# Where the sixteen state products of a batch are summed: TensorE in pairs, or GpSimd in one buffer

## The edit

For steps 32 to 63 GpSimd writes the first product of a batch (n = 0) into a new buffer `yacc` and adds each of the other fifteen to it, each through one of the two product buffers. TensorE adds `yacc` to Y once for each batch, at n = 15. The selector `sel` moves to another place in memory to make room for `yacc`.

```diff
-        sel = sc(NST, BF16)
+        yacc = v2(sc(ND * L), ND)
...
+        sel = mi(NST, BF16)
...
-            return s + 1 if s < PAIRED else PAIRED + (s + 1 - PAIRED) // 2
+            return s + 1 if s < PAIRED else PAIRED + (s + 1 - PAIRED) // NST
...
-                if s <= PAIRED or s % 2:
-                    wait(pool, prod_used, y_sums(s - 2))
-                else:
-                    pool.wait_ge(pair_done, (s - PAIRED) // 2)
-                pool.tensor_tensor(prod[s % 2], hst[s % 2], c_row(s), ALU.mult).then_inc(prod_done, 1)
-                if s >= PAIRED and s % 2:
+                n = s % NST
+                first = s >= PAIRED and n == 0
+                if s < PAIRED + 2 or first:
+                    wait(pool, prod_used, y_sums(s - 2) if s < PAIRED + 2 else y_sums(s - 1))
+                if s > PAIRED + 2 and n > 2:
+                    pool.wait_ge(acc_done, (NST - 1) * ((s - PAIRED) // NST) + n - 2)
+                place = yacc if first else prod[s % 2]
+                pool.tensor_tensor(place, hst[s % 2], c_row(s), ALU.mult).then_inc(prod_done, 1)
+                if s >= PAIRED and n:
                     pool.wait_ge(prod_done, s + 1)
-                    pool.tensor_tensor(prod[1], prod[0], prod[1], ALU.add).then_inc(pair_done, 1)
+                    if n > 1:
+                        pool.wait_ge(acc_done, (NST - 1) * ((s - PAIRED) // NST) + n - 1)
+                    pool.tensor_tensor(yacc, yacc, prod[s % 2], ALU.add).then_inc(acc_done, 1)
...
-                    pe.wait_ge(pair_done, (s - PAIRED) // 2 + 1)
-                mm(Y, ident[:, :], flat(prod[s % 2]), False, s % NST == NST - 1, skip_group_check=True
+                    pe.wait_ge(acc_done, (NST - 1) * ((s - PAIRED) // NST + 1))
+                mm(Y, ident[:, :], flat(prod[s % 2] if s < PAIRED else yacc), False, s % NST == NST - 1, skip_group_check=True
...
-                if 0 <= k - 2 < NS and (k - 2 < PAIRED or k % 2):
+                if 0 <= k - 2 < NS and (k - 2 < PAIRED or (k - 2) % NST == NST - 1):
                     y_add(k - 2)
```

More of the change, by code:

```diff
@@ L284, in flamingo_kernel @@
         dve_chain = sem("dve_chain")
-        b_rdy, dbu_done, da_rdy, pair_done = sem("b_rdy"), sem("dbu_done"), sem("da_rdy"), sem("pair_done")
+        b_rdy, dbu_done, da_rdy, acc_done = sem("b_rdy"), sem("dbu_done"), sem("da_rdy"), sem("acc_done")
         scan_done, prod_done, prod_used = sem("scan_done"), sem("prod_done"), sem("prod_used")
```

## What the kernel has to compute

```python
def step(state, inp):
    d, b, c, u = inp
    dA = jnp.exp(d[..., None] * A)
    state = state * dA + (d * u)[..., None] * b[:, None, :]
    y = jnp.einsum('bdn,bn->bd', state, c)      # n: 16 states
    return (state, y)
...
y = y + D[None, :, None] * x
y = y * silu(z)
```

## Baseline

| | us |
|---|---|
| median of 3 | 676.52 (676.13 to 676.9) |
| profiled execution | 677.53 |
| its span | 675.5 |
| TensorE busy | 541.0 (80%) |
| VectorE busy | 448.2 (66%) |
| ScalarE busy | 365.5 (54%) |
| GpSimd busy | 264.5 (39%) |

### Profiler output for the unedited kernel

One profiled execution on the slowest core, in us unless ns is written; L12 is line 12 of the kernel. 1 busy time (PEld: TensorE's weight loads), 2 busy tenths in 40 slices (PEclk: granted clock), 3 DMA queues, 4 the chain that ended last, 5 costly groups with the idle time before them and its releaser, 6 DMA issues. The chain is left out here.

```text
span 675.5 us, 10697 instructions
## 1 busy us (share of the span) xinstructions
PE 541.0 (80%) x2624; PEld 406.2 (60%) x2624; DVE 448.2 (66%) x1389; ACT 365.5 (54%) x992; POOL 264.5 (39%) x273
## 2 busy tenths in 40 slices
PE   4976687778999999999988889989830799999600
PEld 3432153445677887778866777877620588888500
DVE  3665977678777887777656574565360388888648
ACT  2688775645869667675635845655310354545300
POOL 1233545445544344433046027007117155655600
PEclk9786599999999999999989899999955699999955
DMA  7221567654522312101952019303093358897395
GB/s 241 66 67 35 171 187 206 178 159 160 172 83 94 94 72 59 59 2 56 310 168 67 1 46 355 108 1 109 26 291 112 99 167 233 275 293 238 103 362 203
DMA packets 88601, 96.72 MB, mean 143 GB/s; under 512 B 7234, under 2 KB 80602, under 8 KB 87530
## 3 DMA queue, kind: packets, MB, share of 16 engines
q1 hardware_dynamic: 77498, 75.66, 36.6%
q0 software_dynamic: 6144, 17.34, 7.0%
q10 hardware_dynamic: 4912, 3.17, 1.7%
HBM read 60.20 MB, written 35.78 MB: 142 GB/s over the span
## 5 line engine op out<-in xcount | busy, mean ns | idle before, releaser
L919 PE MATMUL ps<-big 128*128 128x256 f32 (+6 forms) x1800 | 441.7, 385 | 54.0 <-ACT big L821 18.8
L919 PEld LDWEIGHTS ps<-big 128*128 128x128 f32 (+2 forms) x1800 | 300.1, 182 | 155.5 <-issue 33.4
L573 POOL TENSOR_TENSOR big<-big 128x512 f32<-128x512 f32 x64 | 86.7, 1355 | 158.3 <-DVE big L1409 137.7
L606 POOL DMA_INDIRECT dispatched<-big x64 | 62.1, 970 | 79.9 <-DVE big L1599 44.7
L1517 DVE CUSTOM_DVE_ANT_0 big<-ps,big 128x256 f32<-128x256 f32 x128 | 49.1, 421 | 57.4 <-PE ps L919 54.7
L815 ACT ACTIVATE big<-big 128x256 f32<-128x256 f32 x128 | 57.9, 500 | 53.6 <-DVE big L1528 53.3
L630 POOL DMA_INDIRECT expert_out<-big x64 | 61.4, 959 | 56.0 <-issue 41.7
L804 ACT ACTIVATE big<-big 128x256 f32<-128x256 f32 x128 | 63.3, 499 | 2.0 <-DVE big L1517 1.7
L919 PE MATMUL ps<-big,ident 128*128 128x512 f32 x96 | 59.8, 710 | 0.4
L722 ACT ACTIVATE big<-big 128x255 f32<-128x255 f32 x128 | 56.9, 498 | 1.6 <-issue 0.8
L899 ACT ACTIVATE big<-ps 128x256 f32<-128x256 f32 x64 | 24.6, 384 | 49.4 <-PE ps L1261 49.1
(11 more groups left out here) (198 smaller groups left out, 639.1 us busy)
## 6 DMA issues: line engine op xcount, KB each, us to landing
dispatched<-initrec SPq DMA_DIRECT2D x8, 1092.0 KB, 8.9
big<-dispatched SPq DMA_DIRECT2D x32, 273.0 KB
big<-state_rows SPq DMA_DIRECT2D x16, 512.0 KB, 5.4
expert_out<-zeros SPq DMA_DIRECT2D x8, 1024.0 KB, 7.6
big<-in_L_ffn_w_gate SPq DMA_DIRECT2D x32, 256.0 KB, 5.0
big<-in_L_ffn_w_up SPq DMA_DIRECT2D x32, 256.0 KB, 5.3
big<-in_L_ffn_w_down SPq DMA_DIRECT2D x32, 256.0 KB, 5.3
big<-expert_out SPq DMA_DIRECT2D x3, 2048.0 KB, 12.5
```

Source lines behind the costliest of these rows:

```text
L573: pool.tensor_tensor(prod[s % 2], hst[s % 2], c_row(s), ALU.mult).then_inc(prod_done, 1)
L606: pool.indirect_dma_start(xg_dram, bass.IndirectOffsetOnAxis(loc[:, (2 * b + h) % 4, i:i + 1], 0), rec[:, (2 * b + h) % 4, :], None).then_ ...
L919: mm = lambda o, a, b, s, e, **k: pe.matmul(o, a, b, start=s, stop=e, **k)
```

## Measured

The kernel needs nearly the same time, 0.45% less.

The changed kernel took 673.58 us (median of 16 runs, 670.8 to 677.2), the kernel before 676.61 us (16 runs, 674.06 to 678.35). The ratio is 0.9955 with a 95% interval of 0.9940 to 0.9971, so 3.0 us were gained (2.0 to 4.1), where 10 were forecast. The profiled execution of the changed kernel has a span of 671.8 us.

The account below looks back on a forecast made before the run. The prediction took TensorE as the limit from roughly 180 to 330 us. From 676.5 us it subtracted 12.0 us of removed additions and added 2 us for waits, giving 666.5 us, range 663.5 to 671.

Parts of the forecast that it names:

- 12.0 us leave a saturated engine: Scan of batches 2 and 3 beside the attention heads: removing 14 TensorE additions of 0.86 us saves 12.0 us.
- No slowdown from sharing memory: Same stretch: VectorE's 0.42 us and 0.69 us work keeps its pace beside GpSimd additions, so no slowdown expected.
- 5.2 us of VectorE waits, most of it hidden: Four layer-norm roots behind new GpSimd additions: waits up to 1.3 us each, mostly hidden by TensorE's queue of ready work.
- allowance of 2 us: Same stretch: 2 us taken off the gain for delayed roots and for new waits from VectorE at 80% of a step.
- Nothing tied to a fixed time: Later stages: they depend on nothing tied to a fixed time, so the gain should reach the end.
- The rival: Norms and scan's buffers: all 17.8 us of added GpSimd work on the path against 12.0 saved, 682.3 us; slower 0.05.

Follow-up runs that it names:

- GpSimd's part alone: The kernel before with TensorE's sixteen additions kept and fourteen more 128x512 additions on GpSimd into an unread buffer: 680.34 us against 676.21 us, ratio 1.0067.

## Afterwards

### Why the prediction was wrong

The main cause of the small gain, 3.0 us for a forecast of 10, is twofold. The reckoning is for the stage in which the change acts, from about 161 to 313 us. TensorE's fourteen additions were worth 7.0 us there and not 12.0: with them taken away alone, and GpSimd's work as before, the stage shrank by 6.98 us. And GpSimd's fourteen new additions took 5.0 of these back, nearly all of it at four steps where VectorE normalizes: with the reciprocal root computed ahead of the addition at these steps, and the four additions cut short, the stage was 6.87 us shorter than before, against 1.96 us with the change as it was made.

- **"12.0 us leave a saturated engine"** is the step that failed first. The price of one addition, 0.86 us, was right: at the seven steps where it counted in full, the gain was 0.85 to 0.87 us. That it counts in every step was read from a busy share of 25.00 of 25 us and from an idle time of 1.4 us in 150, and this doesn't follow. The 28 matmul records of additions from 180 to 330 us were taken for the fourteen that go, but two of the additions there stay (at 233.23 and 315.27 us), and two of those that go stand before, at 161.29 and 170.14 us, where TensorE was busy for only 17.01 of 20 us. With five of the additions cut to two columns, these two and three inside the full stretch, the kernel took 676.09 us against 676.35 us, where 4.3 us were to be had if TensorE were the limit there.

  At one of these steps, at 202 us, the rows show that the length is set by a chain through the other engines: VectorE's scan, the reciprocal behind it in its program, then ScalarE's normalization and evacuation, then TensorE. The addition there shrank from 1.02 to 0.28 us, and TensorE then waited 0.79 us for ScalarE, where before it had shown no wait at all. The ends of matmuls are modelled: an addition that holds the engine for 0.86 us stands in the trace with 1.02 us, and so covers a small wait behind it. In the changed kernel the matmuls' wait for that evacuation grew from 1.3 to 6.4 us. The weight loads had shown it in the kernel before: from 180 to 330 us they waited 4.2 us for it, at six places, and four of these are right behind the four additions in that stretch whose removal gave 0.2 us or less. The busy share of the weight loads was lower as well, 20.78 and 18.95 of 25 us where the matmuls had 25.00 and 24.29. The Trainium skill, in Perfetto Trace Analysis, section Identifying the Most-Contended Engine, says that matmul busy time is not a good measure of how close a kernel comes to what the hardware allows, and that the matmul work as a share of the peak and the busy share of the weight loads are to be used instead. This case agrees on the matmul busy time: from 275 to 300 us, with matmuls busy for 24.29 of 25 us, one of the two additions taken away gave nothing.
- **"No slowdown from sharing memory"** was wrong. It was read from instructions that take an operand from PSUM: those keep their 0.42 and 0.69 us (0.40 to 0.43 and 0.67 to 0.69) in the stage of all seven traces. VectorE's normalizations, from SBUF to SBUF, took 1.68 us instead of 0.74 beside a GpSimd addition, and its scans, with two inputs in SBUF, up to 1.94 us instead of 1.22; such scans stood in the kernel before too. That is why computing the root ahead of the new addition gave only 2.0 us of the 5.4 expected: the addition then ran beside the normalizations. Cutting the four additions short gave another 2.9 us.
- **"5.2 us of VectorE waits, most of it hidden"**: the waits were there, at four steps and of the size named (1.35 us for 1.3 us), but each made its own step as late as the wait was long. VectorE's next scan stands behind the normalization and feeds the chain above. Only about 0.7 us in all came back a step or two later. With TensorE's additions left in place more of it was hidden: GpSimd's new additions alone lengthened the stage by 3.63 us and not by 5.0. The allowance of 2 us for everything on this side should have been 5.
- **"Nothing tied to a fixed time" behind the stage** held: with the change, every attention head behind the stage up to 344 us keeps the lead of 2.3 us. Then the profiled lead grew once, by 1.6 us, where the kernel before had a stretch of half clock (3.4 us at 1.2 instead of 2.4 GHz) that the changed kernel's profile doesn't have (shown below). Five of the seven kernels have that stretch in their profile and two don't; with one profile of each it is open whether it comes with the kernel or with the execution. So the stage, where both have nearly the same clock, was used for the reckoning. Inside the stage the changed kernel had 3.4 us of half clock at 168 to 172 us, as had the three others with GpSimd's new additions; it lost 0.46 us at the two scans there, and the kernel with the root first and the four additions cut short lost 0.13 at the same two.
- **The rival** (all 17.8 us of GpSimd's work on the path) was priced too high: GpSimd's part alone cost 4.5 us. What counted was the late roots and the additions that ran beside VectorE's normalizations, not the sum of GpSimd's work. The likeliest case lay between the two, and the sum was off by 5.0 us on TensorE's side and 3.0 us on GpSimd's, partly offset by what came outside the stage: 1.96 us there, 3.0 us in the whole time. That last difference of 1 us lies within the interval, and its cause is open.

### What to carry to other kernels

Before pricing work that is taken from a "full" engine, look at each step for what would hold the next instruction if this one were gone: here five of fourteen additions could be cut from 512 columns to two for 0.2 us of the stage, and three of the five stood where TensorE looked full. The wait stood in the rows of the weight loads, and the distance from one start to the next showed it too. Check as well that the work to be taken away lies inside the stretch that was read. When work is moved to an idle GpSimd, its idle share is not the price list: ask which small result stands behind the new instruction in its queue, and which of VectorE's instructions that read two inputs from SBUF, or go from SBUF to SBUF, will run beside it. Test an order change together with its neighbour, since a wait that is removed can come back as a longer instruction.

### What the runs showed of the hardware

GpSimd and VectorE hold each other up when both work in SBUF, and in these rows the one that started later lost. In the kernel before, at k = 36, GpSimd's addition started first and VectorE's scan lost 0.72 us (its usual time is 1.22 us):

```profile
167.85 1.27 POOL L576 TENSOR_TENSOR big<-big 128x512 f32<-128x512 f32 x1
...
168.27 1.94 DVE L1409 TENSOR_TENSOR_SCAN big<-big 128x512 f32<-128x512 f32 x1
```

At k = 44 of the same kernel VectorE's conversion from f32 to bf16 in SBUF started first and kept its 0.69 us, while GpSimd's addition took 1.62 us instead of 1.27:

```profile
207.48 0.69 DVE L1491 TENSOR_SCALAR big<-big 128x1024 bf16<-128x1024 f32 x1
207.68 1.62 POOL L576 TENSOR_TENSOR big<-big 128x512 f32<-128x512 f32 x1
208.09 0.68 DVE L1523 COPY big<-ps 128x512 f32<-128x512 f32 x1
208.69 1.70 DVE L1409 TENSOR_TENSOR_SCAN big<-big 128x512 f32<-128x512 f32 x1
```

The last two rows show both kinds in one place: the copy from PSUM keeps its time beside the addition, the scan behind it loses 0.48 us. The Trainium skill, in SBUF — State Buffer, section SBUF: two separate sides, calls the port pair that the two engines share an exclusive lock: of a GpSimd instruction and a VectorE instruction of certain kinds, those with two SBUF inputs among them, the one that starts first keeps it for its whole length, and the other blocks. The traces agree in both orders, with delays that are 0.1 to 0.3 us shorter than the profiled overlap: the scans lost 0.72 of 0.85 us and 0.48 of 0.61, GpSimd's addition 0.35 of 0.49, and the normalizations with the root computed first 0.94 of 1.21.

The granted clock can fall to the lower of its two levels, 1.2 for 2.4 GHz, for 3.4 us, in one kernel and not in the other, at the same place of the program. TensorE had been busy for 2.89 of the 5 us ahead of it, and as long in the changed kernel, where the clock stayed at 1.00. The kernel before, TensorE alone in two stretches, and then the time from VectorE's one-hot sum (L1575) to the next transposes (L1155):

```profile
337.00:342.00 5.00, 2.89 (x18) 1.00 1.13 309
342.00:347.00 5.00, 5.00 (x16) 0.66 0.58 190
```

```profile
343.16 1.02 DVE L1575 TENSOR_REDUCE big<-big 128x64 f32<-128x512 f32 x1
...
347.52 0.60 PE L1155 MATMUL ps<-ident,big 128*128 128x128 f32 x4
```

The changed kernel, TensorE in the stretches at the same place, and then the same two instructions:

```profile
334.60:339.60 5.00, 2.89 (x18) 1.00 1.16 309
337.00:347.00 10.00, 7.84 (x38) 1.00 0.66 196
```

```profile
340.77 1.03 DVE L1581 TENSOR_REDUCE big<-big 128x64 f32<-128x512 f32 x1
...
343.51 0.60 PE L1161 MATMUL ps<-ident,big 128*128 128x128 f32 x4
```

The same work took 4.36 us with the clock at 1.2 GHz for part of it and 2.74 us at 2.4 GHz, a difference of 1.6 us in the two profiles, over half of the gain that was to be explained.
